# Cross attention: pieces of 512 keys for the row maxima, and one joint piece for the last 65 keys

### What does this kernel compute?

```python
q = _split_heads(x @ qw + qb)                 # 8 batches, 16 heads, 256 queries
k = _split_heads(ctx @ kw + kb)               # 1601 keys
v = _split_heads(ctx @ vw + vb)
scores = jnp.einsum('bqhd,bkhd->bhqk', q, k) / np.sqrt(D // H).astype(np.float32)
scores = scores + mask
probs = jax.nn.softmax(scores, axis=-1)       # needs the maximum over the 1601 keys of a row
out = jnp.einsum('bhqk,bkhd->bqhd', probs, v)
```

### Which lines change?

The pieces become 512 keys wide: three of them per head and query half. The 65 keys that are left over are computed for both query halves into one bank, by two matmuls, and reduced by one instruction with two outputs per partition. A step has 14 grains instead of 16. The plan spreads 14 grains over the 13 tiles of a step in place of 16.

```diff
+WIDE = 512
+GRAINS = 4 * (NCTX // WIDE) + 2
...
-    T, G, LEAD = NTILES, 16, 3
+    T, G, LEAD = NTILES, GRAINS, 3
...
-    rest = [[(s, qt, u, a, w) for qt in range(QT) for u, (a, w) in enumerate(chunks)] for s in range(2)]
+    rest = [[(s, qt, u) for qt in range(QT) for u in range(NCTX // WIDE)] + [(s, None, None)] for s in range(2)]
...
+    EDGE = WIDE * (N // WIDE)
+    REST = N - EDGE
...
-                nc.tensor.matmul(GRAIN[n % NG][:, 0:w], k.QP[half, p, b * S + 128 * qt:b * S + 128 * (qt + 1)],
-                                 k.KP[half, p, a:a + w], start=True, stop=True).then_inc(m_ready, 1)
+                s, qt, chunk = grains[u]
+                if qt is not None:
+                    grain_product(g, s, qt, GRAIN[n % NG][:, :], WIDE * chunk).then_inc(m_ready, 1)
+                    return
+                for qt in range(QT):
+                    last = grain_product(g, s, qt, GRAIN[n % NG][:, REST * qt:REST * (qt + 1)], EDGE)
+                last.then_inc(m_ready, 1)
+
+            def grain_product(g, s, qt, out, a):
+                b, p = batch_of(g)
+                half = slice(HALF * s, HALF * s + CROSS_ROWS)
+                return nc.tensor.matmul(out, k.QP[half, p, b * S + 128 * qt:b * S + 128 * (qt + 1)],
+                                        k.KP[half, p, a:a + out.shape[1]], start=True, stop=True)
...
-                nc.vector.tensor_reduce(MG[:, g % 4, 2 * s + qt, chunk:chunk + 1], GRAIN[n % NG][:, 0:w],
-                                        AX.X, ALU.max).then_inc(m_read, 1)
+                s, qt, chunk = grains[u]
+                if qt is not None:
+                    out, x = MG[:, g % 4, 2 * s + qt, chunk:chunk + 1], GRAIN[n % NG][:, :]
+                else:
+                    out = MG[:, g % 4, 2 * s:2 * s + 2, N // WIDE]
+                    x = GRAIN[n % NG][:, 0:QT * REST].rearrange("p (q n) -> p q n", q=QT)
+                nc.vector.tensor_reduce(out, x, AX.X, ALU.max).then_inc(m_read, 1)
```

More of the change, by code:

```diff
@@ L1241, in cross_plan, with grain_order @@
     return plan + [("o", 0, 0), ("neg", 0, 2), ("split", 0, 2)]
-def grain_order(chunks):
-    rest = [[(s, qt, u, a, w) for qt in range(QT) for u, (a, w) in enumerate(chunks)] for s in range(2)]
+def grain_order():
+    rest = [[(s, qt, u) for qt in range(QT) for u in range(NCTX // WIDE)] + [(s, None, None)] for s in range(2)]
     order, half = [], 0
@@ L1286, in phase_cross @@
     nc = k.nc
-    T, N, G = NTILES, NCTX, 16
+    T, N, G = NTILES, NCTX, GRAINS
     rows = [min(128, N - 128 * t) for t in range(T)]
@@ L1291, in phase_cross @@
     chunks = [(c * CW, min(CW, N - c * CW)) for c in range(4)]
-    grains = grain_order(chunks)
+    grains = grain_order()
+    EDGE = WIDE * (N // WIDE)
+    REST = N - EDGE
     NV = len(V_BURSTS)
@@ L1373, in grain @@
                 b, p = batch_of(g)
-                s, qt, _, a, w = grains[u]
-                half = slice(HALF * s, HALF * s + CROSS_ROWS)
                 if n >= NG:
@@ L1601, in maxima @@
                 n = G * g + u
-                s, qt, chunk, a, w = grains[u]
                 if u == 0 and g >= 4:
```

### What did one profiled run look like?

How to read it: one execution, slowest core, us unless ns; L and a number is a source line. 1 busy time by engine, 2 the same in 40 slices (tenths; PEclk the granted TensorE clock), 3 DMA queues, 4 the chain that set the end, 5 groups by cost and what they waited for, 6 DMA issues and landing times. The chain is left out here.

```text
span 1259.3 us, 32719 instructions
## 1 busy us (share of the span) xinstructions
PE 1061.4 (84%) x11548; PEld 571.8 (45%) x11548; DVE 987.4 (78%) x2786; ACT 858.6 (68%) x1759; POOL 407.2 (32%) x838
## 2 busy tenths in 40 slices
PE   5899984799999999999999999996678879349993
PEld 2444433244444444444444444443334436338882
DVE  7577855688889888898888988993779967766664
ACT  3488862187888878888788887885379955325553
POOL 4222113223050230512305133002533425636661
PEclk8799997699999999999999999999879989669997
DMA  7932215613324133231332303100462031201113
GB/s 192 206 76 60 48 42 131 164 48 90 81 52 114 34 92 79 60 106 34 96 75 67 99 8 98 48 2 8 116 137 69 14 113 50 84 13 45 48 47 115
DMA packets 90178, 96.35 MB, mean 77 GB/s; under 512 B 18569, under 2 KB 76337, under 8 KB 90018
## 3 DMA queue, kind: packets, MB, share of 16 engines
q1 hardware_dynamic: 85922, 87.96, 28.0%
q0 software_dynamic: 2496, 5.12, 1.5%
q10 hardware_dynamic: 1600, 1.18, 0.3%
HBM read 67.62 MB, written 27.82 MB: 76 GB/s over the span
## 5 line engine op out<-in xcount | busy, mean ns | idle before, releaser
L1606 DVE TENSOR_REDUCE MG<-bank 128x1 f32<-128x401 f32 (+1 forms) x1024 | 515.4, 566 | 71.1 <-PE bank L1385 69.5
L1525 ACT ACTIVATE PT<-bank 128x512 f32<-128x512 f32 (+1 forms) x624 | 334.4, 598 | 52.5 <-PE bank L1403 52.0
L1403 PE MATMUL bank<-QP,KP 54*128 54x256 bf16 (+1 forms) x1664 | 253.0, 273 | 10.8 <-ACT PT L1525 1.4
L1385 PE MATMUL bank<-KP,QP 54*128 54x401 bf16 (+1 forms) x1024 | 236.2, 343 | 11.5 <-DMA KP<-ctx_k_parts 6.6
L1423 PE MATMUL bank<-PT,VP 128*9 128x256 f32 (+1 forms) x2688 | 197.2, 366 | 0.8 <-ACT XT L1525 0.8
L1696 POOL TENSOR_TENSOR MP<-MN,ZERO 128x4 bf16<-128x4 f32 x128 | 26.6, 208 | 417.8 <-DVE MN L1613 412.8
L1403 PEld LDWEIGHTS bank<-QP,KP 54*128 54x128 bf16 (+1 forms) x1664 | 111.6, 96 | 100.8 <-ACT PT L1525 24.3
L1385 PEld LDWEIGHTS bank<-KP,QP 54*128 54x128 bf16 x1024 | 75.5, 94 | 121.6 <-DVE MG L1606 97.9
L1525 ACT ACTIVATE XT<-bank 128x512 f32<-128x512 f32 (+1 forms) x208 | 117.1, 599 | 19.6 <-PE bank L1403 19.3
L1030 PE MATMUL bank<-QP,KP 51*128 51x256 bf16 x512 | 96.4, 281 | 22.1 <-ACT QP L959 8.8
L1423 PEld LDWEIGHTS bank<-PT,VP 128*9 128x9 f32 (+1 forms) x2688 | 76.1, 90 | 57.8 <-issue 20.8
(11 more groups left out here) (287 smaller groups left out, 1850.8 us busy)
## 6 DMA issues: line engine op xcount, KB each, us to landing
KP<-ctx_k_parts SPq DMA_DIRECT2D x128, 100.1 KB
ctx_k_parts<-KPARTS SPq DMA_DIRECT2D x16, 600.4 KB
KP<-ctx_k_parts SPq DMA_DIRECT2D x128, 50.0 KB
CN<-in_ctx SPq DMA_DIRECT2D x8, 768.0 KB
RAW<-in_w_gate_up SPq DMA_DIRECT2D x8, 512.0 KB, 3.7
QP<-q_parts SPq DMA_DIRECT2D x20, 192.0 KB
ctx_k_parts<-KPARTS SPq DMA_DIRECT2D x16, 200.1 KB
UQ<-bias_table SPq DMA_DIRECT2D x4, 768.0 KB, 6.4
```

The costliest lines, as they stand in the source:

```text
L1385: nc.tensor.matmul(GRAIN[n % NG][:, 0:w], k.QP[half, p, b * S + 128 * qt:b * S + 128 * (qt + 1)], k.KP[half, p, a:a + w], start=True, stop ...
L1403: return nc.tensor.matmul(bank[0:rows[t], S * at:S * (at + 1)], k.KP[half, p, 128 * t:128 * t + rows[t]], k.QP[half, p, b * S:(b + 1) * S] ...
L1525: nc.scalar.activation(PT[n % NP][0:rows[t], :], bank_of("s", g, t)[0:rows[t], :], ACT.Exp).then_inc(exp_done, 1)
L1606: nc.vector.tensor_reduce(MG[:, g % 4, 2 * s + qt, chunk:chunk + 1], GRAIN[n % NG][:, 0:w], AX.X, ALU.max).then_inc(m_read, 1)
```

### What were the times without the change?

| | before |
|---|---|
| median of 3 runs | 1254.29 us (1253.43 to 1262.91) |
| profiled execution, its own time | 1261.19 us |
| span of the profile | 1259.3 us |
| TensorE matmul (PE) busy | 1061.4 us (84%) |
| TensorE weight load (PEld) busy | 571.8 us (45%) |
| VectorE (DVE) busy | 987.4 us (78%) |
| ScalarE (ACT) busy | 858.6 us (68%) |
| GpSimd (POOL) busy | 407.2 us (32%) |
| granted TensorE clock, share of full speed | 0.929 |

### What did the forecast say?

The prediction took VectorE as nearest to the limit in its ring with TensorE in the cross attention. Some 8 us from fewer reductions and 12 us from covered idle time made 20 us: 1234 us, range 1215 to 1252 us.

### What happened to the run time?

The kernel now needs 0.76% less time.

| | before | after |
|---|---|---|
| median of 18 runs | 1260.24 us | 1250.4 us |
| ratio, 95% interval | | 0.9924 [0.9908, 0.9939] |
| span of the profile | 1259.3 us | 1249.3 us |
| TensorE matmul busy | 1061.4 us (84%) | 1059.5 us (85%) |
| VectorE busy | 987.4 us (78%) | 975.5 us (78%) |

The account below looks back on a forecast made before the run.

Parts of the forecast that it names:

- VectorE is nearest to being the limit: In each cross-attention step's ring of engines, VectorE was taken as closest to the limit: 16 reductions take 7.7 of 8.79 us.
- The term of 12 us for the idle time after the bursts: Fuller banks cover VectorE's 0.21 and 0.40 us idle after value bursts; a third counted, 0.2 us per step, 12 us.
- The term of 8 us for two instructions fewer: VectorE reads the same elements in 14 instructions: 7.6 instead of 7.7 us per step, some 8 us in 64 steps.
- The way to the other side: Adjacent joint pieces before the longest value burst starve VectorE 0.3 us more per step: 1268 us; slower by over 1%, 0.11.

### Why was the prediction right in its direction and wrong in its size?

The prediction was 1234 us, 20 us of gain counted from 1254.29 us, the median of the first three runs. The gain is 9.6 us (ratio 0.9924 [0.9908, 0.9939], 1250.4 us beside 1260.24 us), so the time stayed within 1%, the case that I held for the less likely one (0.27 beside 0.62 for faster). It lies inside the range of 1215 to 1252 us, but the gain is about half of the forecast one.

**The main cause.** VectorE held up little of the kernel before, the change took that little away, and what is left of the steps belongs to TensorE and ScalarE. TensorE makes its products with the values in three bursts per step. In a plain step, one without work for another batch, VectorE held TensorE up only between the second and the third of them. TensorE took 3.37 us there, 3.13 us with VectorE's reads in the kernel before cut to 256 keys, and 3.18 us after the change. After the change VectorE is off the path. With each wide reduction reading only half its keys, the changed kernel took 1248.89 us (ratio 0.9905 [0.9879, 0.9932]), although VectorE's busy time between 300 and 500 us fell from 175.55 to 112.88 us. A plain step stayed at 8.62 us, and a batch of eight steps at 77.1 us. TensorE, which does its work in one fixed order with waits for ScalarE's exponentials, sets the steps then: with half of its products with the values left out the kernel took 1217.87 us, and the plain step fell to 7.77 us.

**The step that failed: "VectorE is nearest to being the limit".** I took this from the weight loads' waits for VectorE (28.7 us in 200 us) and from the 7.7 us of reductions in a step of 8.79 us. The kernel before with its reads cut to 256 keys took 1252.64 us (ratio 0.9941 [0.9916, 0.9966]): 7.4 us was about all that VectorE cost there, so no saving on its reads or on its idle time could bring 20 us. A wait of a weight load need not be a wait of TensorE, since matmuls ahead of it can still be running: in the kernel before the weight loads of the pieces waited 97.9 us for the maxima in all, while the matmuls of the same line sat idle for 11.5 us, 6.6 us of it for a DMA. What the waits showed rightly is that TensorE and VectorE wait for each other by turns; they do not tell whose work the loop consists of.

The Trainium skill ("Perfetto Trace Analysis", Identifying the Most-Contended Engine) has the engine of the highest occupancy optimized first; for TensorE it warns that matmul busy time is no good measure of how close the engine is to its peak, and has it judged by the matmul work done as a share of the peak and by the busy share of its weight loads. In this case the weight loads' share did not point to the limit: between 300 and 500 us the weight loads were busy 92.08 of 200 us and VectorE 175.55 us, yet halving VectorE's reads left the steps as they were. TensorE's matmul row, at 189.70 us, pointed to the right engine here.

**The term of 12 us for the idle time after the bursts** is the one that broke the sum: nothing of it came. I said that four full banks, 2.4 us of reductions instead of 1.9, would cover the 0.21 and 0.40 us of VectorE's idle time in a step, and that a third of these would come back. The 0.21 us went, the 0.40 us became 0.35 us, and 0.31 us came up after the third burst, so the sum went from 0.61 to 0.66 us. Behind the second burst the wait is not one for banks: TensorE had first waited 0.22 and 0.19 us for ScalarE and then done its burst. VectorE's idle time there was slack, and covering it brought nothing; the first part of the step (from VectorE's first read to the read after the second burst) even grew, from 5.13 to 5.23 us. A cause for this is only argued: between 300 and 900 us a wide matmul took 383 ns where one of 401 keys had taken 337 ns, and such matmuls stand ahead of the scores after a burst and ahead of the first read.

**The term of 8 us for two instructions fewer** was sized about right as reading time (its own figures, 7.7 and 7.6 us per step, give 6.4 us; the first step's reads, without a gap, took 7.79 us before and take 7.67 us). That it comes close to the whole gain is in part luck. Between the second burst and the next step VectorE has six reads, two of them short, where there had been seven; that is where it counted in a plain step, and in all about 7.4 us was to be had from VectorE. The rest of the gain is not VectorE's: with the reads cut to 256 keys in both kernels the changed one was still 3.75 us shorter (1248.89 us beside 1252.64 us, 598.9 us beside 602.7 us from the first step's negation to the last). The sum put nothing down for TensorE's pieces getting other widths and places. Once VectorE was off the path the number of its instructions no longer mattered to the steps: with the rest of the keys read by two instructions again, 16 per step as before, the plain step took 8.63 us as with 14, and the time was 1253.72 us (ratio 0.9942 [0.9922, 0.9962]).

**The way to the other side.** I named the two joint pieces next to each other before the longest burst, with VectorE starved by 0.3 us in each step and 1268 us in all. The starving came true to 0.01 us (0.31 us), its price did not. With the joint pieces moved to places 8 and 9 of the step the 0.31 us vanished, a plain step fell to 8.47 us and a batch of eight from 77.1 to 76.8 us; the whole took 1245.0 us (ratio 0.9891 [0.9843, 0.9938]). So their place costs some 3 to 5 us, and not through VectorE, whose reading could be halved without shortening the plain step.

**What stays open** is how TensorE's part divides between its own work and the waits for ScalarE, and which of the new widths and places of the pieces brought the 3.75 us. With half of the exponentials left out the time was 1240.92 us (ratio 0.9866 [0.9815, 0.9916]), with half of the products with the values left out 1217.87 us. In undisturbed batches eight steps fell from 77.1 to 73.5 and to 69.6 us, so both are in the loop, and of these two cuts the one in TensorE's work brought more.

### What carries over to other kernels?

Where two engines wait for each other through a ring of banks, neither the busy shares nor the sums of waits say which one sets the time: split a step into the stretches in which an engine has no idle time, and count a saving on that engine in those stretches alone. Idle time of an engine behind another's long burst is not a gain to be collected unless the other engine waits for it in turn. A run in which the suspect does half its work shows at once what it costs: in the changed kernel it moved the time by no more than the measurement is uncertain (0.9905 beside 0.9924). Run it on both kernels: what is still between them then, here 3.75 us, the change owes to something else.

### What did the runs show of the hardware?

A reduction out of PSUM has a fixed part. With the 65 keys that are left over read by two instructions instead of one, over the same elements, VectorE's busy time rose from 975.5 to 982.5 us for 128 instructions more, 55 ns each. The spacing of reads in a run agrees: 0.60 us for 512 keys and 0.48 us for 401 leave an estimate of 0.06 us beside 1.06 ns per element. From the kernel before to the changed one the busy time of the reductions fell by 94 ns for each of 128 instructions fewer, but that holds a second saving: the reads come in 202 runs without a gap in place of 240, and the last read of a run counts in full (683 ns for a wide one) where the others count 0.60 us. The Trainium skill ("Perfetto Trace Analysis", Optimizing Scalar/DVE Operations) gives about 125 ns for VectorE on PSUM; the measured figure is about half of that.

In the run with half of the products left out, three of the steps took 12.95 to 14.44 us where the others of their place took 8.57 us. VectorE's timeline around one of them, and the busy times (stretch, length, then busy time and count for PE, PEld, DVE, ACT and POOL, granted clock, DMA):

```profile
337.71 0.19 DVE L1635 TENSOR_TENSOR SUMS<-SUMS 128x32 f32<-128x32 f32 x1 [3.16 <-DMA SUMS<-half_sums]
```

```profile
336.00:340.00 4.00, 1.10 (x5) 0.51 (x6) 2.25 (x6) 0.97 (x3) 0.00 (x0) 0.74 0.08 12
340.00:344.00 4.00, 3.91 (x25) 1.17 (x23) 3.56 (x7) 3.06 (x7) 0.00 (x0) 0.50 0.10 33
344.00:348.00 4.00, 4.00 (x40) 1.80 (x43) 2.18 (x7) 2.85 (x7) 0.82 (x4) 0.50 0.63 175
```

VectorE, whose next instruction took the softmax sums, sat 3.16 us until they had landed. TensorE was busy for 1.10 of 4 us there, and then its granted clock stood at 0.50, the lower of its two levels (1.2 GHz), from 340 to 348 us. The step took 12.95 us in place of 8.57 us and the one behind it 11.16 us in place of 9.52 us, so a wait of 3.16 us cost 6.0 us. Three such waits, 11.4 us in all, made three batches 6.0 to 7.5 us longer than the 69.6 us of the others, some 20 us together. In the kernel before the waits for these sums came to 1.2 us. That run's gain of 32.5 us is understated by about as much.
